# A table of node rows in fp32 with one product per pick, and marks made by single comparisons

### Which function is being tuned?

```python
edge_index = jnp.stack([src, dst])
h = jnp.maximum(_layernorm(x), 0.0)
# layer 0: attention over 100 relations, summed by edge_index[0]
theta_r = jnp.maximum(r_ij @ mlp_w1 + mlp_b1, 0.0) @ mlp_w2 + mlp_b2
h_i_r = h[src] * jnp.cos(theta_r) + c_r
score = (h @ W)[src] @ a1 + (h_i_r @ W_r) @ a2 + (h @ W)[dst] @ a3
edge_e = jnp.exp(-jnp.where(score > 0, score, 0.2 * score))
h_local = segment_sum(edge_e[:, None] * (h @ W)[dst], src) / segment_sum(edge_e, src)
x = x + jax.nn.elu(h_local)
# layer 1: messages of 8 edge types, summed by dst
h = jnp.maximum(_layernorm(x), 0.0)
msgs = relu(einsum('ni,rio->rno', h, weight)[edge_type_8, src] + bias)
x = x + segment_sum(msgs, dst)
```

### What was edited?

The table holds fp32 and is copied once per window; `middle` on VectorE, the second copy on ScalarE and the subtraction on GpSimd that made the other two parts are gone, and ranks are taken two per window. A pick is one fp32 product in place of three bf16 ones, so `oneT_a` and `oneT_b` are fp32. `one_a`, and `one_b` in the groups that VectorE marks, are made by 8 (6) single comparisons of `iota_c` (fp32) with one number per partition, each writing 128 bf16 columns, in place of one two-tensor comparison of 1024 (768) columns. The marks that GpSimd makes are as before.

```diff
@@ -206,17 +206,17 @@
         MSG_BANKS = (0, 1, 2, 0, 1, 2, 1)
         h_t = sb("h_t", [P, HR, D])
         hT = sb("hT", [P, HR, P])
-        table = sb("table", [P, NW, 3, TS], BF16)
-
-        table_flat = table[:, :, :, :].rearrange("p w k c -> p (w k c)")
-        far = table_flat[:, 0:2 * QB * ROW].bitcast(F32)
+        table = sb("table", [P, NW, TS])
+
+        table_flat = table[:, :, :].rearrange("p w c -> p (w c)")
+        far = table_flat[:, 0:QB * ROW]
         SPLIT = 28
-        TABLE_HOT = NW * 3 * TS - SPLIT * LEN[0]
-        KEPT = TABLE_HOT // (3 * TS)
-        hot0 = (table_flat[0:EP, TABLE_HOT:].rearrange("p (w c) -> p w c", c=LEN[0]),
+        TABLE_HOT = NW * TS - SPLIT * LEN[0] // 2
+        KEPT = TABLE_HOT // TS
+        hot0 = (table_flat[0:EP, TABLE_HOT:].bitcast(BF16).rearrange("p (w c) -> p w c", c=LEN[0]),
                 area[0:EP, 0:(NW - SPLIT) * LEN[0] // 2].bitcast(BF16).rearrange("p (w c) -> p w c", c=LEN[0]))
-        assert 2 * QB * ROW <= TABLE_HOT and (NW - SPLIT) * LEN[0] // 2 <= INTS and KEPT >= SPLIT
-        tabf = table_flat[:, 0:4 * P * KC + 2 * WIDE].bitcast(F32)
+        assert QB * ROW <= TABLE_HOT and (NW - SPLIT) * LEN[0] // 2 <= INTS and KEPT >= SPLIT
+        tabf = table_flat[:, 0:2 * P * KC + WIDE]
         tab_w["c"] = tabf[:, 0:P * KC]
         tab_i["c"] = tabf[0:2, P * KC:2 * P * KC].bitcast(I32)
         wide = tabf[:, 2 * P * KC:2 * P * KC + WIDE]
@@ -252,14 +252,15 @@
         idx_a = sb("idx_a", [P, HA, GA], I32)
 
 
-        SIZES = (HO * CB * P // 2, 2 * CB * P // 2, 2 * GA * P // 2, 2 * GA * P // 2)
+        SIZES = (HO * CB * P // 2, 2 * CB * P, 2 * GA * P // 2, 2 * GA * P)
         work = sb("work", [P, sum(SIZES)])
 
-        def ring_of(n, h):
-            at = sum(SIZES[:n])
-            return work[:, at:at + SIZES[n]].bitcast(BF16).rearrange("p (h s e) -> p h s e", h=h, e=P)
-
-        one_b, oneT_b, one_a, oneT_a = ring_of(0, HO), ring_of(1, 2), ring_of(2, 2), ring_of(3, 2)
+        def ring_of(n, h, dt):
+            view = work[:, sum(SIZES[:n]):sum(SIZES[:n + 1])]
+            return (view if dt == F32 else view.bitcast(dt)).rearrange("p (h s e) -> p h s e", h=h, e=P)
+
+        one_b, oneT_b = ring_of(0, HO, BF16), ring_of(1, 2, F32)
+        one_a, oneT_a = ring_of(2, 2, BF16), ring_of(3, 2, F32)
         w8_sb = work[:, 0:R8 * P].rearrange("p (r n) -> p r n", n=P)
 
         hidT = work[:, 0:HK * R].rearrange("p (k r) -> p k r", k=HK)
@@ -271,10 +272,8 @@
         offs_i = work[0:KB, at + 3 * LEN[0] // 2:at + 5 * LEN[0] // 2].bitcast(I32)
         at += 5 * LEN[0] // 2
         fallmask = work[0:EP, at:at + EC // 2].bitcast(BF16)
-        RT, LEAD = 4, 5
         DENSE_BANKS = (2, 3, 7)
-        rest = work[:, SIZES[0] + SIZES[1]:SIZES[0] + SIZES[1] + RT * TS].rearrange("p (t c) -> p t c", t=RT)
-        assert at + EC // 2 <= SIZES[0] + SIZES[1] and RT * TS <= SIZES[2] + SIZES[3]
+        assert at + EC // 2 <= SIZES[0] + SIZES[1]
         pos = (onehots[0:EP, 0:LEN[0]], work[0:EP, 0:LEN[1]], work[0:EP, 0:LEN[2]])
         assert max(LEN[1:]) <= HK * R and LEN[1] * NF <= HC * GC * P
 
@@ -369,10 +368,7 @@
         h_turned = sem("h_turned")
         hT_ready = sem("hT_ready")
         dense = sem("dense")
-        high = sem("high")
-        rest_mid = sem("rest_mid")
-        mid = sem("mid")
-        low = sem("low")
+        rows_kept = sem("rows_kept")
         a_rec = [sem(f"a_rec{h}") for h in range(HA)]
         a_idx = sem("a_idx")
         a_one = sem("a_one")
@@ -422,9 +418,6 @@
                 skip_runtime_bounds_check_because="the table is clamped to 0..top where it is made")
             return values
 
-        def rest_of(n):
-            return rest[:, n % RT, 0:TC]
-
         def dense_of(n):
             return bank[DENSE_BANKS[n % 3]][:, 0:TC]
 
@@ -443,10 +436,10 @@
             return slice(COL[t], COL[t] + LEN[t])
 
         def ranks_in(n):
-            return range(EARLY + n, min(EARLY + n + 1, NW))
-
-        def part_of_table(window, k):
-            return table[:, ds(window, 1), k, 0:TC].rearrange("p o c -> p (o c)")
+            return range(min(EARLY + 2 * n, NW), min(EARLY + 2 * n + 2, NW))
+
+        def table_of(window, a, b):
+            return table[:, ds(window, 1), a:b].rearrange("p o c -> p (o c)")
 
         def since(eng, s, value):
 
@@ -722,15 +715,10 @@
 
 
             pool.wait_ge(ln_ready, 1)
-            for n in range(NW + LEAD):
-                if n < NW:
-                    since(pool, h_turned, n + 1 - HR)
-                    nc.gpsimd.tensor_scalar(h_t[:, n % HR, :], xs[:, n, :], ln_r[:, n:n + 1], ln_b[:, n:n + 1],
-                                            ALU.mult, ALU.add).then_inc(h_ready, 1)
-                if n >= LEAD:
-                    pool.wait_ge(mid, n - LEAD + 1)
-                    nc.gpsimd.tensor_tensor(part_of_table(n - LEAD, 2), rest_of(n - LEAD), part_of_table(n - LEAD, 1),
-                                            ALU.subtract).then_inc(low, 1)
+            for n in range(NW):
+                since(pool, h_turned, n + 1 - HR)
+                nc.gpsimd.tensor_scalar(h_t[:, n % HR, :], xs[:, n, :], ln_r[:, n:n + 1], ln_b[:, n:n + 1],
+                                        ALU.mult, ALU.add).then_inc(h_ready, 1)
 
 
             pool.wait_ge(recs_out, 16)
@@ -1044,24 +1032,12 @@
 
             scales(1)
 
-            def middle(n):
-                dve.wait_ge(high, n + 1)
-                since(dve, low, n + 1 - RT)
-                v.tensor_tensor(rest_of(n), dense_of(n), part_of_table(n, 0), ALU.subtract).then_inc(rest_mid, 1)
-
-            for w in range(EARLY):
+            for w in range(NW):
                 keep_rank(0, w)
-            for n in range(NW + 2):
-                for w in ranks_in(n):
-                    keep_rank(0, w)
-                    if w == NW - 1:
-                        put_places(0, rec_x)
-                if n >= 2:
-                    middle(n - 2)
+            put_places(0, rec_x)
 
 
             dve.wait_ge(tables, 32)
-            dve.wait_ge(low, NW)
             dve.wait_ge(recs_out, 16)
             dve.wait_ge(first_out, 16)
 
@@ -1071,8 +1047,9 @@
                 dve.wait_ge(a_rec[j], 16 * GA * (i + 1))
                 link(v.tensor_tensor(rel_a[:, p, :], rec_a[:, j, :, F_DST], tab_w["d"][:, ds(n * GA, GA)], ALU.subtract))
                 since(dve, a_turned, n - 1)
-                v.tensor_tensor(one_a[:, p, :, :], iota_cb[:, :].unsqueeze(1).to_broadcast([P, GA, P]),
-                                rel_a[:, p, :].unsqueeze(2).to_broadcast([P, GA, P]), ALU.is_equal).then_inc(a_one, 1)
+                for c in range(GA):
+                    last = v.tensor_scalar(one_a[:, p, c, :], iota_c[:, :], rel_a[:, p, c:c + 1], None, ALU.is_equal)
+                last.then_inc(a_one, 1)
 
                 link(v.scalar_tensor_tensor(q_a[:, p, :], rel_a[:, p, :], -127.0, rel_a[:, p, :], ALU.add, ALU.mult))
                 link(v.tensor_scalar(m_a[:, p, :], q_a[:, p, :], 0.0, OUT, ALU.is_gt, ALU.mult))
@@ -1095,6 +1072,7 @@
             mark_records(0, 1)
             marks(1, range(10, LOADED))
             mark_records(0, 2)
+            dve.wait_ge(rows_kept, NW)
             numbers(2, rec_z)
             v.tensor_copy(hi_last[:, :], hi_src[:, cols_of(2)])
             dve.wait_ge(ints_read, 2 * PARTS)
@@ -1148,9 +1126,10 @@
                 g = i * KT + k
                 dve.wait_ge(b_rel, g + 1)
                 since(dve, b_onew, g + 1 - HO)
-                v.tensor_tensor(one_b[:, k % HO, :, :], iota_cb[:, :].unsqueeze(1).to_broadcast([P, CB, P]),
-                                rel_b[:, k % 2, :, :].rearrange("p b q -> p (b q)").unsqueeze(2).to_broadcast([P, CB, P]),
-                                ALU.is_equal).then_inc(b_one, 1)
+                for c in range(CB):
+                    last = v.tensor_scalar(one_b[:, k % HO, c, :], iota_c[:, :], rel_b[:, k % 2, c // QB, c % QB:c % QB + 1],
+                                           None, ALU.is_equal)
+                last.then_inc(b_one, 1)
 
             def score(i, k):
 
@@ -1335,21 +1314,18 @@
             act.wait_ge(var_ready, 1)
             s.activation(ln_d[:, :], ln_v[:, :], ACT.Sqrt).then_inc(std_ready, 1)
             act.wait_ge(tails_out, 16 * (PARTS + 1))
-            for n in range(NW + 2):
+            for n in range(NW + 1):
                 if n < NW:
                     act.wait_ge(h_turned, n + 1)
                     s.activation(hT[:, n % HR, :], bank[n % HR % 2][:, 0:P], ACT.Relu).then_inc(hT_ready, 1)
-                if 1 <= n <= NW:
+                if n >= 1:
                     if n - 1 == KEPT:
                         act.wait_ge(rank_kept, SPLIT)
                     act.wait_ge(dense, n)
-                    s.copy(part_of_table(n - 1, 0), dense_of(n - 1)).then_inc(high, 1)
-                if n >= 2:
-                    act.wait_ge(rest_mid, n - 1)
```

(19 more changed lines are left out.)

### Where does the old version spend its time?

One profiled execution on the slowest core, in us unless ns is written; L12 is line 12 of the kernel. 1 busy time (PEld: TensorE's weight loads), 2 busy tenths in 40 slices (PEclk: granted clock), 3 DMA queues, 4 the chain that ended last, 5 costly groups with the idle time before them and its releaser, 6 DMA issues.

```text
span 2732.3 us, 62766 instructions
## 1 busy us (share of the span) xinstructions
PE 1787.6 (65%) x13921; PEld 1491.5 (55%) x13922; DVE 1685.8 (62%) x6702; ACT 955.0 (35%) x2685; POOL 1968.3 (72%) x2127
## 2 busy tenths in 40 slices
PE   2777654438888888888788577555555555555554
PEld 2555433327777777667677433555555555555554
DVE  6754451118777777777677675556565565565654
ACT  1622212217767777677788675000000000000000
POOL 0777777777777777777899611777777777777774
PEclk8865656559999999999999888777777777777766
DMA  3022222225444444443333345222222222222225
GB/s 88 20 57 66 52 63 53 54 68 133 115 114 116 117 117 112 112 123 104 88 107 105 91 182 212 55 55 54 55 55 54 55 54 54 55 55 54 55 54 80
DMA packets 397064, 226.26 MB, mean 83 GB/s; under 512 B 276854, under 2 KB 362896, under 8 KB 396970
## 3 DMA queue, kind: packets, MB, share of 16 engines
q1 hardware_dynamic: 344490, 119.28, 18.9%
q0 software_dynamic: 52480, 105.88, 14.1%
HBM read 140.75 MB, written 87.57 MB: 84 GB/s over the span
## 4 chain that ended last, share of the span: by engine, by line
PE 27%; issue 23%; DVE 19%; POOL 14%; DMA 6%; DVEq 4%; ACT 4%; SPq 2%; ACTq 0%; POOLq 0%
PE bank L1507 26%; POOL rows_d L750 12%; DMA rows_d<-area,idx_a 5%; DVE xs L1289 5%; DVE onehots L1162 4%; DVE area L1187 3%; ACT onehots L1425 3%; DVE onehots L1281 3%; DVEq L420 2%; POOL work L763 1%; DVEq L1187 1%; DVE cap_b L1177 1%; DVE sc_b L1168 1%; SPq L575 1%; PE bank L1668 1%
## 5 line engine op out<-in xcount | busy, mean ns | idle before, releaser
L750 POOL DMA_INDIRECT rows_d<-area,idx_a x832 | 917.3, 1103 | 261.8 <-issue 251.7
L801 POOL DMA_INDIRECT area<-msg_d,rec_c x808 | 763.8, 945 | 355.5 <-issue 348.2
L1507 PE MATMUL bank<-area,onehots 128*128 128x128 f32 x3232 | 574.5, 355 | 460.1 <-DVE onehots L1281 232.2
L1507 PEld LDWEIGHTS bank<-area,onehots 128*128 128x128 f32 x3232 | 545.8, 265 | 489.4 <-issue 485.3
L1507 PE MATMUL bank<-table,work 128*128 x5736 | 564.8, 229 | 35.2 <-issue 30.4
L1507 PEld LDWEIGHTS bank<-table,work 128*128 128x128 bf16 x5736 | 435.0, 99 | 160.5 <-issue 63.2
L1289 DVE TENSOR_TENSOR xs<-xs,bank 128x256 f32 x808 | 338.0, 418 | 225.7 <-PE bank L1507 109.9
L1425 ACT ACTIVATE onehots<-work,cap_b 128x128 f32<-128x128 bf16 x1080 | 334.8, 392 | 103.9 <-DVE cap_b L1177 98.6
L1507 PE MATMUL bank<-xs,onehots 128*128 128x130 f32 x2160 | 296.3, 289 | 101.0 <-DVE area L1187 100.4
L1281 DVE TENSOR_SCALAR onehots<-table,rel_c 128x256 f32<-128x256 f32 x808 | 248.5, 368 | 145.8 <-PE bank L1507 140.0
L1507 PEld LDWEIGHTS bank<-xs,onehots 128*128 128x128 f32 x2160 | 265.7, 197 | 117.1 <-issue 96.8
(11 more groups left out here) (217 smaller groups left out, 1589.1 us busy)
## 6 DMA issues: line engine op xcount, KB each, us to landing
xs<-rows_d SPq DMA_DIRECT2D x540, 132.0 KB
msg_d<-area SPq DMA_DIRECT2D x49, 512.0 KB, 2.6
rec_a<-rec_d SPq DMA_DIRECT2D x832, 2.5 KB
rows_d<-area,idx_a POOLq DMA_INDIRECT x832
rec_c<-rec_d SPq DMA_DIRECT2D x808, 2.5 KB
area<-msg_d,rec_c POOLq DMA_INDIRECT x808
out_x<-xs SPq DMA_DIRECT2D x1, 3072.0 KB
xs<-in_x SPq DMA_DIRECT2D x6, 448.0 KB, 6.4
```

The lines of the kernel that those rows point to most:

```text
L750: nc.gpsimd.indirect_dma_start(out=rows_d[0:E + (PARTS - 1) * TAIL, :], out_offset=bass.IndirectOffsetOnAxis(ap=idx_a[:, j, c:c + 1], axis=0),
L801: nc.gpsimd.indirect_dma_start(out=msg_c[:, g, j, :], out_offset=None, in_=msg_d[:, :], in_offset=bass.IndirectOffsetOnAxis(ap=rec_c[:, g, ...
L1507: return t_.matmul(o, l, r, start=start, stop=stop)
```

### How fast was the old version?

| | before |
|---|---|
| median of three runs | 2735.6 us |
| profiled execution, its own time | 2734.13 us |
| its span, and granted TensorE clock | 2732.3 us, 0.803 of full speed |
| busy: TensorE (PE), VectorE (DVE) | 1787.6 us (65%), 1685.8 us (62%) |
| busy: ScalarE (ACT), GpSimd (POOL) | 955.0 us (35%), 1968.3 us (72%) |
| record scatters, L750 (x832) | 917.3 us, 1103 ns each |
| bf16 picks on TensorE, L1507 table,work (x5736) | 564.8 us busy |
| fp32 weighted sums, L1507 xs,onehots (x2160) | 296.3 us busy |
| wide comparison L1151, 128x768, in 700 to 800 us | 953 ns each |
| TensorE busy in 90 to 100 us | 9.62 of 10 us |

### What did the forecast say?

GpSimd's record scatters were taken to set the pace from about 130 to 1300 us, with VectorE becoming the limit beside the sums after the change. Sum: 2735.6 - 7 - 17 - 6 = 2705 us, range 2662 to 2742.

### What happened to the run time?

Change in run time: +2.5%.

The kernel after took 2801.15 us (median; 2799.36 to 2803.64) against 2734.49 us of the kernel before on the same chip: a ratio of 1.0251, 95% interval 1.0238 to 1.0264, 2.5% slower. The profiled execution has a span of 2798.8 us.

The account below looks back on a forecast made before the run.

Parts of the forecast that it names:

- The table's stage: Table stage: GpSimd's 596 ns per window go, but TensorE is almost full there; some 6 us come back.
- Records placed alone: Groups of records without edge sums: some 0.15 us in each of 44 groups, giving back 7 us.
- The picks in fp32: TensorE's picks: cost the same, three bf16 passes of 80 to 90 ns against two fp32 ones of about 130 ns.
- The rival that single comparisons hold scatters up for as long as the wide form does: Scatters shut out as long as before, VectorE's period grows a little, time 2735 us; chance 0.12.
- the records beside the sums: Record groups placed beside edge sums: net 0.3 us less in each of 58 groups, 17 us.
- the price of a comparison: On VectorE: 160 to 200 ns for 128 columns, so 20 comparisons take 3.2 to 4.0 us against 3.1 us.
- the slower case of the prediction: Beside the scatters a comparison costs over 220 ns, VectorE's period grows 0.5 us or more, time 2750 us; slower 0.20.
- VectorE's slack: Beside the sums VectorE waits for finished scatters only 25.9 us in 600 us, 0.5 us per 11.8 us.
- Edge sums alone, messages and gather: Edge sums alone and messages: forecast to stay as they were.

### Why was the prediction wrong?

The main cause of the 66 us: beside the edge sums VectorE sets the pace after the change, and the single fp32 comparisons cost it 221 to 224 ns each. A turn of four groups of records needs 80 of them, 17.8 us, where four wide comparisons of 1.22 us and eight of 0.95 us took 12.5 us. With both marks made wide again and the rest of the change kept, the ratio to before fell from 1.0251 to 1.0008 and the turn from 54.5 to 47.9 us; with the comparisons alone made cheaper by 34 to 52 ns, by reading bf16, at the same number and place of instructions, the turn fell to 51.5 us and the ratio to 1.0094. The second cause is VectorE's code, which is fetched anew in each turn: its stops for that are 4.2 us per turn longer than before and took up the room that it had.

- The table's stage was forecast to give 6 us, since GpSimd's subtraction goes but TensorE is nearly full there. Right: the first scatter starts 7.0 us earlier.
- Records placed alone were forecast to give 7 us, because a scatter is no longer held up under a wide comparison. Right in kind, low in size: 11.7 us. With the fp32 table alone nothing is gained there (467.2 us for 44 groups, from 465.5), with single comparisons for the records 454.3 us. The Trainium skill, "SBUF — State Buffer", section "Who interferes with whom", says that a VectorE instruction with two SBUF inputs contends with a GpSimd instruction that reads SBUF. The traces agree: a scatter takes 0.97 us by itself and 1.99 us under the wide comparison of 1.23 us.
- The picks in fp32 were forecast to cost the same as three bf16 passes. Right: they keep TensorE busy for 564.5 us, from 564.8, and with table and picks changed, wide marks and the loop back in its place in the code, the kernel is at 0.9986 of before. TensorE's granted clock beside the sums was 0.97 before and 0.94 there, at the same turn, so the clock did not set the turn. In the kernel after it was 0.88, but between 700 and 1300 us VectorE shows no wait for TensorE.
- The rival that single comparisons hold scatters up for as long as the wide form does is refuted: the scatters' mean in 700 to 800 us fell from 1183 to 986 ns. The 1.6 us per group of eight that this gives reached nobody. GpSimd turned them into waiting, 41.9 us in 100 instead of 20.7.
- The step that failed is the one on the records beside the sums, forecast as 0.3 us less per group of records, 17 us in all (58 groups were counted, 15 turns of four make 60); it became 1.8 us more (7.3 us per turn of four groups), and the whole stretch 81.5 us longer. Two terms were off. The first is the price of a comparison, put at 160 to 200 ns by scaling a train of 228 columns at 221 ns down to 128 columns. It does not scale: 128 columns, compared with one number per partition in place of a constant, cost 221 to 224 ns. I had the limit itself right (VectorE), and the slower case of the prediction had this very condition, a comparison of over 220 ns, but its 2750 us took only 0.5 us per group for it; the 80 comparisons alone add 5.3 us per turn, 1.3 us per group.
- The second is VectorE's slack. It waited 0.5 us per group for finished scatters, and I counted those 2 us per turn as room. In the kernel after they are used up before the first comparison: VectorE's loop (320 instructions before, 388 after) lies elsewhere in the code, and code is fetched anew, about five packets of 8 KB per turn. With wide marks it has 320 instructions again, only starting 94 instructions earlier since the table stage is shorter, and is fetched too. VectorE's stop at the head of a turn goes from 1.1 us to between 3.6 and 4.0 us, and a second one of 1.3 to 1.8 us follows it. With wide marks, where the second stop is missing, this cost only 0.7 us per turn, as it took the place of the waits, and putting that loop back where it was, by 94 increments ahead of it, undid it. But it left nothing to absorb the dearer comparisons: with wide marks, 72 increments that touch no data made the turn 7.3 us longer, all of their time. The Trainium skill, "Runtime: NRT & Kernel Launch", section "Instruction fetch mechanics", says that a taken branch to code outside the window that the engine holds forces a fetch before execution goes on; the packets and the gap of 2.9 us behind VectorE's branch agree. The blocks are given there as 16 KiB; the packets measured here have 8 KB.
- In VectorE's own time the 7.3 us of a turn are 5.0 us more busy, 2.7 us more at the head and 1.5 us at the second stop, less some 2 us of waits for scatters that are gone. By what was put back, 0.7 us are the loop's place in the code and 6.6 us the single comparisons, of which 4.9 us are VectorE's busy time. The rest of those 6.6 us is idle time of VectorE, and the traces show where it lies: the second stop stands in every turn of the kernel after (1.3 to 1.8 us) and in none with wide marks, and with single marks for the sums alone the stop at the head is 5.3 to 6.0 us instead of 3.7 to 4.1. An 8 KB packet of code starts just ahead of or in each of them, so I read them as waits for code; whether the loop's length or its place brings them was not separated.
- Whether the loop of 388 instructions could be placed so that it is not fetched anew was not tried. An estimate from the stops: the turn would be about 50.3 us (54.5 - 2.7 - 1.5), still 3.1 us above before.
- Edge sums alone, messages and gather were forecast to stay. They took 3.7 us longer; the cause stays open.

### What carries over to other kernels?

Before giving work to an engine that waits only a few per cent in a stage, price each instruction by a train of its own form and length, not by scaling a longer one: here 128 columns cost as much as 228. Removing a stall on one engine gives back time only as far as the next engine has room, so add up that engine's stage first. After any edit to a program with long loops compare the packets of the instruction queue: a loop can start to be fetched anew because code far ahead of it was added or removed, as the one of 320 instructions did here.

### What did the hardware show that I had not expected?

- A single comparison of 128 fp32 columns with one number per partition costs 221 to 224 ns in a train; 228 fp32 columns against a constant had cost 221 ns. The same 128 columns read as bf16 cost 175 to 189 ns.
- The same loop of 320 instructions is fetched about five times 8 KB per turn at instructions 1327 to 1647 of VectorE's program, and hardly at all at 1421 to 1741; that alone moved the kernel from 1.0008 to 0.9986 of the kernel before. At the first place VectorE's program stands still for 2.9 us behind the branch that closes the loop, at the second for 0.2 us.
- An increment of a semaphore on VectorE took 0.1 us of its program (72 of them made a turn 7.3 us longer).
